# A gated quantized attention and FFN kernel: first loads reordered over two queues, part of the centering moved to GpSimd

**Profiler page.** How to read it: one execution, slowest core, us unless ns; L and a number is a source line. 1 busy time by engine, 2 the same in 40 slices (tenths; PEclk the granted TensorE clock), 3 DMA queues, 4 the chain that set the end, 5 groups by cost and what they waited for, 6 DMA issues and landing times.

```text
span 736.2 us, 9194 instructions
## 1 busy us (share of the span) xinstructions
PE 699.1 (95%) x3411; PEld 323.4 (44%) x3411; DVE 365.8 (50%) x662; ACT 239.8 (33%) x266; POOL 55.4 (8%) x171
## 2 busy tenths in 40 slices
PE   0885999999999999999999999999999999999997
PEld 0642444444444444444444444444444444444443
DVE  3568443966554655655323566767432432432201
ACT  3642629945641443442104284401111101101000
POOL 1113000010110110110000000000010110110000
PEclk9996999999999999999999999999999999999999
DMA  7899879005583965966542463004242232232311
GB/s 284 256 336 233 211 280 327 16 1 86 143 215 101 226 163 127 222 164 170 122 136 85 102 229 115 1 0 69 47 108 48 74 105 45 78 103 39 88 57 58
DMA packets 126917, 96.98 MB, mean 132 GB/s; under 512 B 104224, under 2 KB 104224, under 8 KB 122912
## 3 DMA queue, kind: packets, MB, share of 16 engines
q1 hardware_dynamic: 124640, 90.20, 45.5%
q10 hardware_dynamic: 2240, 6.29, 2.3%
HBM read 54.53 MB, written 16.78 MB: 97 GB/s over the span
## 4 chain that ended last, share of the span: by engine, by line
PE 91%; DMA 6%; SPq 1%; ACT 1%; ACTq 0%; issue 0%; DVE 0%
PE Y L697 60%; PE Y L670 28%; DMA KW<-in_ctx 2%; PE corr L686 2%; DMA A1T<-XT 2%; DMA stage<-in_ctx 1%; DMA par<-in_L_xattn_x_zp 1%; SPq L251 0%; ACT XT L540 0%; SPq L264 0%; ACTq L577 0%; ACTq L480 0%; SPq L288 0%; ACT cq L501 0%; ACT XT L501 0%
## 5 line engine op out<-in xcount | busy, mean ns | idle before, releaser
L697 PE MATMUL Y<-KW,XT 128*128 128x512 fp8e4 x2048 | 443.3, 379 | 0.0
L697 PEld LDWEIGHTS Y<-KW,XT 128*128 128x128 f16 x2048 | 197.9, 98 | 238.0
L670 PE MATMUL Y<-A,A1T 128*128 128x512 bf16 x1024 | 227.6, 384 | 15.1 <-DMA A1T<-XT 13.1
L670 PEld LDWEIGHTS Y<-A,A1T 128*128 128x128 bf16 x1024 | 100.6, 99 | 139.6 <-issue 17.0
L926 DVE SCALAR_TENSOR_TENSOR X<-Y,par,X 128x512 f32<-128x512 f32 (+1 forms) x64 | 48.0, 750 | 207.2 <-PE Y L697 207.2
L565 ACT ACTIVATE hl<-X,w 128x512 f16<-128x512 f32 (+1 forms) x64 | 51.7, 809 | 230.3 <-DMA XT<-hl 143.0
L794 DVE BATCH_NORM_STATS2 bn<-X 128x6 f32<-128x512 f32 (+1 forms) x128 | 78.9, 678 | 2.0 <-issue 1.6
L919 DVE SCALAR_TENSOR_TENSOR X<-Y,par,X 128x512 f32<-128x512 f32 x64 | 47.3, 744 | 43.5 <-PE Y L670 43.5
L941 DVE TENSOR_TENSOR hl<-xn,hl 128x512 f16<-128x512 f32 x64 | 44.3, 692 | 44.4 <-ACT hl L565 42.9
L551 ACT ACTIVATE a<-uq,par 128x512 bf16<-128x512 uint8 x32 | 23.0, 720 | 129.1 <-DVE uq L827 123.8
L501 ACT ACTIVATE cq<-stage,par 128x1024 uint8<-128x1024 f32 x44 | 52.1, 1226 | 12.9 <-DVE A L861 11.3
(11 more groups left out here) (51 smaller groups left out, 167.5 us busy)
## 6 DMA issues: line engine op xcount, KB each, us to landing
stage<-in_ctx SPq DMA_DIRECT2D x44, 512.0 KB, 5.9
out<-X SPq DMA_DIRECT2D x15, 1024.0 KB, 4.5
X<-in_x SPq DMA_DIRECT2D x12, 1024.0 KB, 6.7
KW<-in_ctx SPq DMA_DIRECT2D x16, 512.0 KB, 5.7
X<-in_x ACTq DMA_DIRECT2D x4, 1024.0 KB, 9.6
KW<-in_L_ffn_kernel SPq DMA_DIRECT2D x2, 2048.0 KB, 11.4
stage<-in_ctx ACTq DMA_DIRECT2D x4, 512.0 KB, 8.2
XT<-hl SPq DMA_TRANSPOSE x64, 3.2
```

The source lines that it names most:

```text
L670: last = nc.tensor.matmul(Y[y % 4][:, :], A1T[:, t, m, :], A2[:, C % 2, t, :], start=(t == 0), stop=(t == KT - 1))
L697: last = nc.tensor.matmul(Y[q % 4][:, :], XT[:, p, t // UK, h, t % UK, :], KW[:, t, q * W:(q + 1) * W], start=(t == 0 and h == 0), stop=(t ...
```

**Old kernel.**

| quantity | before |
|---|---|
| median of 3 runs | 738.36 us (736.52 to 738.39) |
| profiled execution, time | 738.03 us |
| profiled execution, span | 736.2 us |
| TensorE matmul busy | 699.1 us (95%) |
| VectorE busy | 365.8 us (50%) |
| ScalarE busy | 239.8 us (33%) |
| GpSimd busy | 55.4 us (8%) |

**Reference program.**

```python
def fake_quant(x, scale, zp):
    q = jnp.clip(jnp.round(x / scale + zp), 0.0, 255.0)
    return (q - zp) * scale

def xattn(x1, x2):      # x1 (2, 1024, 2048), x2 = ctx_4096 (2, 2048, 2048)
    return jnp.matmul(fake_quant(x1, x1_scale, x1_zp), fake_quant(x2, x2_scale, x2_zp))

def ffn(x, kernel, scale):   # the last fifth of x's columns is multiplied by -4
    x_ei = jnp.concatenate([x[..., :1638], -4.0 * x[..., 1638:]], axis=-1)
    return scale * jnp.einsum('bsi,if->bsf', x_ei, kernel)

x = x + jnp.tanh(g_xattn[0]) * xattn(layernorm(x), ctx_4096)
x = x + jnp.tanh(g_ffn[0]) * ffn(layernorm(x), L0_ffn_kernel, L0_ffn_scale)
```

**Patch.** SP's queue loads the four scales and zero points, tiles 0 and 1 of x, granules 4 to 7 and the gains, and then only turns the eight tiles; ScalarE's queue loads granules 0 to 3, tiles 2 to 7 and granules 8 to 23 between its computations. GpSimd instead of VectorE centers granules 8 to 23. The order of the first sixteen groups, VectorE's order of work, the place of the weight conversions on ScalarE and the warming matmuls of TensorE (60 instead of 235) change with it; the column sums of chunk 0 now go ahead of the first group.

```diff
@@ -172,8 +172,8 @@
         half = MT // 2
 
 
-        first_groups = [(0, 0), (0, 1), (1, 0), (1, 1), (0, 2), (1, 2), (0, 3), (1, 3), (0, 4), (0, 5), (1, 4),
-                        (0, 6), (1, 5), (0, 7), (1, 6), (1, 7)]
+        first_groups = [(0, 0), (0, 1), (0, 2), (0, 3), (0, 4), (0, 5), (1, 0), (0, 6), (1, 1), (0, 7),
+                        (1, 2), (1, 3), (1, 4), (1, 5), (1, 6), (1, 7)]
 
         def g1(b, c, m):
 
@@ -280,32 +280,16 @@
                     .then_inc(xt_turned[q % 2], 16)
 
 
+            for i, t in ((S1, x1_scale), (S2, x2_scale), (Z1, x1_zp), (Z2, x2_zp)):
+                sp.dma_start(pc(i), t.rearrange("(a b) -> a b", a=1).broadcast_to([P, 1])).then_inc(scale_in, 16)
             load_x(0)
-
-            sp.wait_ge(scale_in, 16 * 4)
             load_x(1)
+            for g in range(4, NG):
+                load_ctx(g)
             for i, t in ((GA, g_attn), (GF, g_ffn), (KS, kw_scale)):
                 sp.dma_start(pc(i), t.rearrange("(a b) -> a b", a=1).broadcast_to([P, 1])).then_inc(gain_in, 16)
-            for g in range(4, 8):
-                load_ctx(g)
-            turn_tile(0)
-            load_ctx(8)
-            load_ctx(9)
-            load_x(2)
-            load_ctx(10)
-            turn_tile(1)
-            for g in range(11, 16):
-                load_ctx(g)
-            load_x(3)
-
-            for L in (2, 3, 4):
+            for L in range(MT):
                 turn_tile(L)
-            load_ctx(16)
-            load_ctx(17)
-            for L in (5, 6, 7):
-                turn_tile(L)
-                load_ctx(2 * L + 8)
-                load_ctx(2 * L + 9)
             for g in range(24, 28):
                 load_ctx(g)
             load_kw(0)
@@ -448,8 +432,25 @@
                 pool.wait_ge(pool_step, n + 4)
                 gt(w[:, 3:4], w[:, 0:1], mv2[:, p, 0:1], ALU.mult).then_inc(w2_ready, 1)
 
+            def centered(*gs):
+
+                for g in gs:
+                    C, j = divmod(g, NG)
+                    if j == 0 and C == 2:
+
+                        pool.wait_ge(y_ready, a2_users_done(0))
+                        pool.wait_ge(*summed_up(0))
+                    pool.wait_ge(c_scaled, g + 1)
+                    nc.gpsimd.tensor_scalar(A2[:, C % 2, j * GK:(j + 1) * GK, :], cq(g, g % 4), 1.0, pc(N2),
+                                            ALU.mult, ALU.add).then_inc(a2_first, 1)
+
             for L in range(MT):
                 rstd1(L, L % 2, 4 * L)
+                if L == 5:
+                    pool.wait_ge(a2_first, NG)
+                if L >= 5:
+                    centered(2 * L - 2, 2 * L - 1)
+            centered(*range(14, 3 * NG))
             for T in range(2):
                 rstd2(T, T, 4 * (MT + T))
             at = 4 * (MT + 2)
@@ -476,11 +477,22 @@
 
         @block.scalar
         def _(act):
-            for i, t in ((S1, x1_scale), (S2, x2_scale), (Z1, x1_zp), (Z2, x2_zp)):
-                act.dma_start(pc(i), t.rearrange("(a b) -> a b", a=1).broadcast_to([P, 1])).then_inc(scale_in, 16)
-            for g in range(4):
-                act.dma_start(stage[:, g], ctx_t[0, :, g * GK:(g + 1) * GK, 0:W]).then_inc(ctx_arrived[g], 16)
-
+            def load_first(g):
+
+                if g >= ROUND:
+                    act.wait_ge(c_scaled, g - ROUND + 1)
+                c, j = divmod(g, NG)
+                arrived = far_arrived[g % ROUND - NEAR] if in_far(g) else ctx_arrived[g % NEAR]
+                act.dma_start(staged(g), ctx_t[0, :, j * GK:(j + 1) * GK, c * W:(c + 1) * W]).then_inc(arrived, 16)
+
+            def load_x(m):
+
+                act.dma_start(X[:, m, :], x_t[0, m]).then_inc(x_first[m], 16)
+
+            for g in range(NEAR):
+                load_first(g)
+            for m in range(2, 5):
+                load_x(m)
             act.wait_ge(scale_in, 16 * 4)
             act.wait_ge(recip_ready, 1)
 
@@ -572,29 +584,36 @@
                     nc.scalar.activation(KW[:, t, :], kw_u8[:, t, :], ACT.Copy, scale=kw_factor(t),
                                          saturate=False).then_inc(kw_ready, 1)
 
-            def load_x(m):
-
-                act.dma_start(X[:, m, :], x_t[0, m]).then_inc(x_first[m], 16)
-
-
-            scale(0, 1, 2, 3, 4)
+            scale(0, 1, 2, 3)
+            load_x(5)
             act.wait_ge(gain_in, 16 * 3)
             nc.scalar.activation(par[:, TA:TF + 1], par[:, GA:GF + 1], ACT.Tanh).then_inc(tanh_ready, 1)
             act.wait_ge(center_ready, 1)
             tile_center(0)
-            scale(5, 6, 7, 8)
+            load_x(6)
+            scale(4, 5)
             tile_center(1)
-            scale(9, 10, 11, 12, 13, 14, 15)
-            load_x(4)
+            load_x(7)
+            scale(6, 7)
+            load_first(8)
+            load_first(9)
             tile_center(2)
-            load_x(5)
-            load_x(6)
-            load_x(7)
-            for L in range(3, MT):
+            for g in (10, 11, 12, 13):
+                load_first(g)
+            tile_center(3)
+            load_first(14)
+            load_first(15)
+            tile_center(4)
+            for L in range(5, MT):
+                scale(2 * L - 2, 2 * L - 1)
                 tile_center(L)
+            scale(14, 15)
+            for g in range(16, 2 * ROUND):
+                load_first(g)
             scale(*range(16, 28))
+            convert_kw(*range(0, 8))
             quantized(3)
-            convert_kw(*range(0, KT - 4))
+            convert_kw(*range(8, KT - 4))
             for q in range(NC):
                 hi(0, 0, q, 0)
                 convert_kw(KT - 4 + q)
@@ -701,21 +720,18 @@
 
 
 
-            WARM = {(0, 1): 85, (1, 0): 40}
-
             def keep_warm(n):
 
                 for _ in range(n):
                     nc.tensor.matmul(corr[:, NC - 1, 0:P], ones[:, :], ones[:, :], start=True, stop=True)
 
-            pe.wait_ge(*a2(4))
-            keep_warm(110)
+            pe.wait_ge(*a2(6))
+            keep_warm(60)
+            column_sums(0)
             for c, m in first_groups:
-                if (c, m) in WARM:
-                    keep_warm(WARM[c, m])
                 product1(0, c, m)
-                if (c, m) in ((1, half - 1), (1, MT - 1)):
-                    column_sums(0 if m < half else 1)
+                if (c, m) == (1, 0):
+                    column_sums(1)
             for b in range(B):
                 for c in range(2 if b == 0 else 0, NC):
                     for m in range(MT):
@@ -853,10 +869,6 @@
 
                 for g in gs:
                     C, j = divmod(g, NG)
-                    if j == 0 and C == 2:
-
-                        dve.wait_ge(y_ready, a2_users_done(0))
-                        dve.wait_ge(*summed_up(0))
                     dve.wait_ge(c_scaled, g + 1)
                     ts(A2[:, C % 2, j * GK:(j + 1) * GK, :], cq(g, g % 4), pc(N2), None, ALU.add)\
                         .then_inc(a2_first, 1)
@@ -969,41 +981,35 @@
 
             stats_of(0)
             centers()
-            centered(0, 1, 2, 3)
+            centered(0, 1)
             tile_round(0)
             stats_of(1)
-            centered(4, 5, 6, 7)
+            centered(2, 3)
             tile_round(1)
-            centered(8, 9)
+            centered(4)
             stats_of(2)
+            centered(5)
             gains()
-            for L in range(2):
-                row_beta(L, L, L)
-            centered(10, 11)
             tile_round(2)
-            centered(12, 13, 14, 15)
-            row_beta(2, 2, 0)
+            row_beta(0, 0, 0)
+            centered(6)
             stats_of(3)
-            stats_of(4)
-            take1(0, 0, 0)
-            take1(0, 0, 1)
-
-            taken = {3: 1, 4: 2, 5: 2, 6: 1, 7: 0}
-            done = 2
+            centered(7)
+
+            taken = {3: 1, 4: 1, 5: 1, 6: 1, 7: 1}
+            done = 0
             for L in range(3, MT):
+                if L + 1 < MT:
+                    stats_of(L + 1)
                 tile_round(L)
-                if L + 2 < MT:
-                    stats_of(L + 2)
-                if L > 3:
-                    row_beta(L - 1, L - 1, (L - 1) % 2)
+                row_beta(L - 2, L - 2, L % 2)
                 for c, m in first_groups[done:done + taken[L]]:
                     take1(0, c, m)
                 done += taken[L]
+            row_beta(6, 6, 0)
             row_beta(7, 7, 1)
             for c, m in first_groups[done:]:
                 take1(0, c, m)
-                if (c, m) == (0, MT - 1):
-                    centered(*range(2 * NG, 3 * NG))
             for c in range(3):
                 scale_corr(c)
             groups(0, 2, range(MT))
```

**Predicted.** TensorE bounds the kernel once fed: (1, 0) ending near 67 us plus 34.6 us of work ends the head at 102 to 103 us instead of 115.3, a gain near 12 us; forecast 726 us, between 718 and 737.

**Outcome.** Slower: a run takes 1.6% more time than it did.

| | before | after |
|---|---|---|
| median | 738.30 us (736.52 to 738.39) | 749.48 us (748.15 to 750.72) |
| profiled execution, time / span | 738.03 / 736.2 us | 750.18 / 748.4 us |
| TensorE matmul busy | 699.1 us | 686.9 us |
| GpSimd busy | 55.4 us | 75.0 us |

The changed kernel is slower by 11.2 us: ratio 1.0157, 95% interval 1.0132 to 1.0182. TensorE is busy for 12.2 us less, of which 8.7 us are the warming matmuls left out (15.1 to 6.4 us); the rest is mostly matmuls that the trace has no record of, so this sum says nothing on useful work.

The account below looks back on a forecast made before the run.

Parts of the forecast that it names:

- From tile 3's rounding near 36 us, tile 7 is rounded near 58: VectorE in the head: tile 3 rounded near 36 us, then about 5.3 us a tile, so tile 7 near 58 us.
- the time of (1, 0): The new gate in the head, needing granule 15 centered: (1, 0) was to end near 67 us.
- The 5.3 us a tile: VectorE's time per tile: statistics 2.7, rounding 1.3, and an allowance of 1.3 us for the aggregate, beta and take.
- the nine groups and the column sum: TensorE's work behind (1, 0): 34.6 us at 3.45 each, ending the head at 102 to 103 us instead of 115.3.
- SP's queue for the turns removes the 13 us wait: TensorE's head: tile 2's turn stood behind loads on SP's queue; giving turns that queue removes the 13 us wait.
- The way to a slower kernel that I named: GpSimd centering of some 6 us or more: granule 15 past 80 us, chunk 2 stalls, about 745 us; chance slower 0.12.
- My estimate for two centerings: GpSimd before (1, 0): double VectorE's 0.75 us for each centering, so 3 us for two.
- Later chunks have slack: After the head: GpSimd's granules 16 to 23 have 25 us; ScalarE's weight conversion should be well ahead of chunk 3.

**Why the prediction was wrong.**

**Main cause.** A gain near 12 us was forecast. The change cost 11.2 us (738.3 to 749.5), nearly all of it in the head, the sixteen first groups and two column sums. The new loads and the new order of work each cost about half: the loads alone, under the old order, 5.4 us, and the order on top of them about 6 us. In this section a turn is the transposing DMA of a tile, a group (c, m) the product of tile m with chunk c, 3.45 us of matmul.

The order first: with the new loads and the old order the kernel was 0.77% (0.60 to 0.94) slower than before, with both 1.57% (1.32 to 1.82), and in the traces their heads end at 119.15 and 125.65 us. This difference of 6.5 us closes: the changed kernel begins its useful matmuls 1.4 us later (49.09 against 47.67), spares 7.3 us of warming, and waits 12.5 us (8.93 for the turn of tile 2, 1.61 and 0.53 for GpSimd, 1.17 for the turn of tile 7, and 0.22) where the old order waits for nothing: 1.4 - 7.3 + 12.5 = 6.6. The changed kernel's wait of 1.43 us at the second batch's start comes on top; every traced run of the new order had one there (0.25 us with VectorE centering again, 1.0 to 1.9 us in the others), and none of the old.

The new loads begin the first product at 47.7 instead of 28.4 us. Most of these 19.3 us were absorbed. The kernel before had waits of 12.8 us behind its start (10.78 for tile 2, and 0.53, 0.76 and 0.73), and the one with the new loads none. And the kernel before lost 1.7 us more at the lower level of TensorE's granted clock. Behind 10.78 us without work it was granted 1.2 instead of 2.4 GHz from 64 to 68 us. Its two slow starts, this one and its first product, took 16.42 us for 64 matmuls and 5.26 for 16, against 13.98 and 3.62 at full speed; with the new loads there was one, 5.96 us for 16. That leaves 4.8 us, and the heads differ by 4.0.

The halves hold for this way of adding up only. With the old loads kept, the new order alone cost 14.7 us, and the new loads then gave 3.5 back. So the order cost time with either set of loads, and the loads only under the old order.

Why the new order waits can be read from it, and agrees with the traces, though no run changed TensorE's order alone. Six groups of chunk 0 one after the other give 3.45 us of matmul for each tile, while a tile costs VectorE 4.7 us (from one rounding at 59.35 us to the next at 64.08, with no wait between) and then a turn. With 1.75 MB of the loads left out, where these turns took 4.24 us, TensorE still waited 1.06 and 1.11 us ahead of two groups in a row, and they began 4.72 us apart. The old order has two groups for tiles 0 to 3 early, about 6.9 us of matmul for each. So the old order works on while a turn is under way; the new one has nothing left after two groups and column sums.

**"From tile 3's rounding near 36 us, tile 7 is rounded near 58": failed, and with it the time of (1, 0), which was to end near 67 us.** VectorE rounded tile 3 at 51.4 us and tile 7 at 80.7. These rows are VectorE's of the changed kernel (start, length):

```profile
51.42 1.28 DVE L865 TENSOR_SCALAR XT<-X,w 128x2048 uint8<-128x2048 f32 x1
...
73.69 0.75 DVE L931 SCALAR_TENSOR_TENSOR X<-Y,par,X 128x512 f32<-128x512 f32 x1 [8.15 <-PE Y L689]
...
80.69 1.35 DVE L865 TENSOR_SCALAR XT<-X,w 128x2048 uint8<-128x2048 f32 x1 [0.68 <-POOL w L413]
```

The 36 us was put down without a sum. It missed that ScalarE's tanh needs the gains, which the change puts behind 2 MB of context: ScalarE stood 14.5 us, until 34.3. That is the smaller part: with the gains early tile 3 was rounded at 45.05 us, since between the roundings of tiles 1 and 3 VectorE also has the statistics of three tiles, tile 2's rounding and four centerings. The 5.3 us a tile had the take's work in it, but not that each take (VectorE's adding of a group) stands in VectorE's order ahead of the next tile's statistics and waits for TensorE: (0, 2) waited for its turn, its take held VectorE for 8.15 us, and the tiles behind it came late. The measured interval was (80.7 - 51.4) / 4 = 7.3 us, and 5.6 us with 1.75 MB of loads left out, where that turn was fast. So (1, 0) ended at 89.8 us, not 67. The rest of that line was sized well: from tile 7's rounding done (82.0) to granule 15 centered (89.3) took 7.3 us where 7.5 were allowed; the nine groups and the column sum behind it took 35.9 us, where 34.6 were forecast.

**"SP's queue for the turns removes the 13 us wait": wrong cause.** I read the turn of tile 2 (13.6 us) as held by loads ahead of it on its own queue. The trace of before already spoke against it: VectorE began tile 3's statistics at 50.87 us, just after the turn's issue at 50.66, so the last load ahead of it had landed. It was ScalarE's four tile loads, issued at 47.4 to 50.3 us. Both in the trace of before:

```profile
47.41 1.15 ACTq L577 DMA_DIRECT2D X<-in_x  x2
48.59 1.66 ACTq L577 DMA_DIRECT2D X<-in_x  x2
50.87 0.69 DVE L794 BATCH_NORM_STATS2 bn<-X 128x6 f32<-128x512 f32 x1
```

With three of them held back, in one run, the turn took 5.6 us. The change puts more loads on that other queue beside the turns, and the same turn took 18.4 us. Cutting 1.75 MB of these loads brought it to 8.8 us and the time to within 0.67% (0.50 to 0.83) of before; sending 3 MB of them later, with nothing left out, moved the collision to the turn of tile 4 (11.7 us, 8.5 us of TensorE's time), and the kernel stayed 1.42% (0.97 to 1.87) slower. Turns and loads both have to pass in the head. So the 13 us did not go: TensorE waited 8.93 us for the same turn.

**The late gains: real, but not the cause by themselves.** With the gains early TensorE began at 35.8 instead of 41.9 us, the turns of tiles 0 to 2 took 17 to 20 us, TensorE waited 13.2 us for two of them, and the ratio was 1.0119 (1.0074 to 1.0165), not clearly apart from 1.0157.

**The way to a slower kernel that I named did not come.** It was a GpSimd centering of 6 us or more. One took 1.12 us; with VectorE centering again the kernel took 749.7 us. My estimate for two centerings, 3 us, was a little high (2.25). The Trainium skill (GPSIMD Engine Reference, Engine selection) calls one-input elementwise work on GpSimd roughly line-rate; here it took 1.5 times VectorE's 0.75 us.

**"Later chunks have slack": nearly.** Chunks 2 and 3 and the weights made TensorE wait for nothing more. One wait of 1.43 us at the second batch's start was new; why the new order brings it was not tried.

What stays open: how the 6 us of the order divide between TensorE's order, VectorE's order, the column sums ahead of the first group, and ScalarE's order, which also issues granules 10 to 15 later (47.8 to 53.5 us, beside the turn of tile 2, instead of 42.2 to 44.9). They were only changed together.

**What to carry to other kernels.**

Give a matmul engine that waits for prepared tiles an order in which each tile brings at least as much matmul time as it costs to prepare; here an order that needed less of one operand, but one fresh tile for each group, starved. Before a wait on a transposing transfer is put down to its queue, look for what the other queue moves at that time, and whether the load ahead of it had already landed. Small loads that an in-order engine needs early (here three of 0.5 KB) do not belong behind megabytes, even where moving them alone brings little.

**What the runs showed of the hardware.**

A turn of 512 KB alone took 4.2 us to landing; beside loads on the other queue up to 19.6 us. The DMA view of the changed kernel from 70.2 to 74.6 us, with one turn and nothing else, and from 50 to 68 us, the time of the slow turn of tile 2 (packets and MB of each queue, share of the 16 engines):

```profile
q1 hardware_dynamic: 2080, 0.52, 63.0%
```

```profile
q10 hardware_dynamic: 1599, 3.08, 61.3%
q1 hardware_dynamic: 2618, 0.66, 52.4%
```

A turn is 2080 packets of about 250 bytes, and the granule loads beside it on ScalarE's queue (q10) are in packets of about 1.9 KB (3.08 MB / 1599). The Trainium skill (DMA: Bandwidth & Descriptors, Queues, rings and completion order) says that each DMA engine takes turns between its queues packet by packet. If its packets are those counted here, a small one would by that rule wait for a larger one each time, and a turn beside loads would take far more than twice its time; the 4.2 and 18.4 us agree, but no run varied the packet size.

A centering on GpSimd and a rounding on VectorE took longer side by side. VectorE, then GpSimd, of the changed kernel:

```profile
77.05 2.12 DVE L865 TENSOR_SCALAR XT<-X,w 128x2048 uint8<-128x2048 f32 x1
```

```profile
75.84 2.25 POOL L444 TENSOR_SCALAR A<-cq,par 128x1024 bf16<-128x1024 uint8 x2 [0.35 <-ACT cq L513]
```

The rounding, begun while the second centering ran (until 78.09), took 2.12 us where others took 1.28 to 1.35. With the old loads under the new order a pair of centerings took 3.18 instead of 2.25 us beside a rounding of 2.14. It is under a microsecond each time; with VectorE centering again the kernel took 749.7 us, as long as with GpSimd.

The three 0.5 KB loads behind six large ones on SP's queue took 5.99, 3.10 and 2.73 us of SP's time to issue (0.43 us each before), and landed 15.7 to 21.5 us after their issue (7.0 to 7.9 before).
